# Attention products ahead of later groups' turns, another order on ScalarE, and spare turns on TensorE, in a two-layer expert kernel with a state scan

## The chip, the cores and the metric

The kernel runs on one core of a Trainium2 chip. The metric is device time in microseconds (us). The engines are TensorE (PE; its weight loads are shown apart as PEld), VectorE (DVE), ScalarE (ACT), GpSimd (POOL) and SyncE (SP), which issues most DMAs. They run on their own and wait for each other on semaphores that the kernel sets by hand.

## What is computed

2048 tokens of width 128 go through three blocks: a feed-forward block with attention-like product and experts, a state-space block (in the kernel "mamba"), and the same feed-forward block again.

```
x = L0_attn_x
x = x + 0.5 * _L0_ffn_ref(_layernorm(x), ln1_g, ln1_b, attn_w, ln2_g, ln2_b, gate_w, gate_proj, up_proj, down_proj)
x = x + _L0_attn_ref(_layernorm(x), W_in, conv_w, conv_b, A_log, D, W_x, W_dt, b_dt, W_out)
x = x + 0.5 * _L0_ffn_ref(...)

def _L0_ffn_ref(x, ...):
    h = x + jnp.einsum('bsh,oh->bso', _layer_norm(x, ln1_g, ln1_b), attn_w)
    t = _layer_norm(h, ln2_g, ln2_b).reshape(-1, H)
    logits = jnp.einsum('th,eh->te', t, gate_w)
    top_vals, top_idx = jax.lax.top_k(logits, TOP_K)
    rw = jax.nn.softmax(top_vals, axis=-1)
    ...
    return h + out.reshape(B, S, H)      # out: the two chosen experts of eight, weighted
```

## The kernel before

The 2048 tokens are 16 tiles of 128 rows (`NT`), in four groups of four tiles (`GT`, `NG`). All activations stay on the chip; everything is float32. The layer number is `r` (0 and 1).

**The front of an expert layer** runs from x to the routing plan. For each group g:

1. VectorE measures mean and variance of x (`measure_0`). ScalarE takes the square roots (`std_of`), plain and for the doubled norm. VectorE inverts them and writes `normed` (`normalise_twice`), and signals `rates_ready` and `normed_ready`.
2. ScalarE makes x0, the layer's own normalised input, in four activations (`x0_out`).
3. TensorE turns the four tiles of `normed` (`turn_group(k1, g)`): four transposes into bank 0 or 1, `turned`. ScalarE copies them with scale and bias to aT (`turned_1`), `turned_used`.
4. TensorE makes the attention sum of the group in bank 2 or 3: four products of aT with attn_w, and one 512 wide product of the identity with x0, which adds x0 (`attn_ready`). For the third and fourth group it waits until ScalarE has emptied the bank (`hid_ready`).
5. VectorE measures the sum in the bank (`measure_hid`); ScalarE takes the root and copies the sum to `hid` (`hid_out`); VectorE normalises it into `normed` (`normalise_hid`).
6. The second turn (`turn_group(k2, g)`), ScalarE's copy to tT (`turned_2`), and the router's products, 8 wide, into banks 4 to 7. ScalarE takes the logits, VectorE chooses two experts per token (`choose`), and builds the plan: which row goes where.

Each engine goes through its own list of these steps in the order in which the code is written, so the order of the lists decides who waits. On TensorE it is: turn 0, and then for each g: turn of group g+1, attention sum of g. On ScalarE it is: roots of groups 0, 1, 2; then x0 and copy of group 0; root of 3; x0 and copy of 1; of 2; output of hid 0; x0 and copy of 3; output of hid 1 and 2; copy of the second turn; and so on. On VectorE: measure 0, 1, normalise 0, measure 2, normalise 1, measure 3, normalise 2, 3, then the measurements of the sums, each followed by the normalisation of the group before. In layer 1, groups 0 to 2 were measured during the end of the scan.

**The expert loop** takes 39 steps (`STEPS`) of 128 gathered rows. GpSimd gathers the rows by indirect DMA once the plan is ready, TensorE turns them and makes gate, up and down products. Ahead of the loop TensorE runs 38 spare turns (`SPARE_TURNS`): transposes whose result nobody reads, in banks 4 and 5. In layer 0 the weights come in by DMA from the program's start; `small_in` counts the three small inputs ln_cols, attn_w and router_w, `consts` the constants that GpSimd writes, the identity last.

**The state block** lies between the two layers: projections, a convolution, and a scan of 64 steps in which TensorE turns drives (L1018) and adds transposed states (L1050).

Of the kernel before, what the change touches and what calls it, by code (L numbers as in the profile page):

```python
# [11 lines left out]
P = 128  # L12
D = 128
NT = 16
GT = 4
NG = NT // GT
# [30 lines left out]
C_ROWS = 3  # L47
POOL_RING = 4
ADD_LAG = 3
SPARE_TURNS = 38  # L50


# [16 lines left out]
def macaron(nc, a, out):  # L69
    ctx = ExitStack()  # L70
    with ctx:
        def sb(name, shape, dt=F32):
            return ctx.enter_context(nc.sbuf_tensor(name, shape, dt))
# [5 lines left out]
        bank = ctx.enter_context(nc.psum_tensor("bank", [P, 8, 512], F32))  # L79
        x = sb("x", [P, NT, D])  # L80
        normed = sb("normed", [P, NT, D])
# [10 lines left out]
        ident = sb("ident", [P, P])  # L92
# [427 lines left out]
        def _(eng):  # L520
            s = nc.scalar

            def std_of(k, g):
                now = slice(GT * g, GT * (g + 1))
                eng.wait_ge(var_ready, STAT_ORDER.index((k, g)) + 1)
                ins = s.activation(std[:, 0, now], mv[:, now, 1], ACT.Sqrt, bias=eps[:, 0:1])
                if k in (FFN_LN[0][0], FFN_LN[1][0]):
                    ins = s.activation(std[:, 1, now], mv[:, now, 1], ACT.Sqrt, bias=eps[:, 1:2], scale=1.0 + EPS)
                ins.then_inc(std_ready, 1)

            def turned_out(k, g, dst, scale, bias):

                n = NG * TURN[k] + g
                eng.wait_ge(turned, n + 1)
                s.activation(dst[:, bass.ts(g, GW)], bank[:, n % 2, :], ACT.Identity, bias=bias, scale=scale)\
                    .then_inc(turned_used, 1)

            def ffn(r):
                base = STEPS * r
                k0, k1, k2 = FFN_LN[r]  # L540

                def turned_1(g):
                    turned_out(k1, g, aT, ln_cols[:, 0:1], ln_cols[:, 1:2])

                def turned_2(g):
                    turned_out(k2, g, tT, ln_cols[:, 2:3], ln_cols[:, 3:4])

                def x0_out(g):
                    eng.wait_ge(rates_ready, NG * r + g + 1)
                    for j in range(GT * g, GT * (g + 1)):  # L550
                        ins = s.activation(x0[:, j, :], x[:, j, :], ACT.Identity, bias=centre[:, j:j + 1],
                                           scale=rstd[:, 0, j:j + 1])
                    ins.then_inc(x0_ready, 1)

                def hid_out(g):

                    std_of(k2, g)
                    s.activation(hid[:, GT * g:GT * (g + 1), :].rearrange("p t d -> p (t d)"), bank[:, 2 + g % 2, :], ACT.Copy)\
                        .then_inc(hid_ready, 1)

                for g in range(NG - 1):
                    std_of(k0, g)
                if r == 0:
                    eng.wait_ge(small_in, 16 * 3)
                x0_out(0)
                turned_1(0)
                std_of(k0, 3)
                x0_out(1)
                turned_1(1)
                x0_out(2)  # L570
                turned_1(2)
                hid_out(0)
                x0_out(3)
                turned_1(3)
                hid_out(1)
                hid_out(2)
                turned_2(0)
                hid_out(3)
                def take_logits(g):
                    eng.wait_ge(logits_ready, NG * r + g + 1)  # L580
                    s.activation(logits[:, GT * g:GT * (g + 1), :].rearrange("p t e -> p (t e)"), bank[:, 4 + g, 0:GT * NE], ACT.Copy)\
                        .then_inc(logits_taken, 1)

                for g in range(1, NG):
                    turned_2(g)
                    take_logits(g - 1)
                take_logits(NG - 1)
                eng.wait_ge(gap_ready, r + 1)
                s.activation(ew[:], gap[:], ACT.Exp).then_inc(ew_ready, 1)

                def silu(m):
                    eng.wait_ge(gate_ready, m + 1)
                    if m >= 2:
                        eng.wait_ge(mul_done, m - 1)
                    s.activation(sg[:, m % 2, :], bank[:, m % 2, :], ACT.Silu).then_inc(silu_done, 1)  # L595

                def weights(n):
                    m = base + n
                    e = eng.value_load(expert[0:1, n:n + 1], min_val=0, max_val=NE - 1)
                    if m >= W_RING:  # L600
                        eng.wait_ge(up_ready, m - W_RING + 1)
                    for k, whole in ((0, gate_w), (1, up_w)):
                        s.activation(w_now[n % W_RING][:, k, :], whole[:, bass.ds(e, 1), :].rearrange("p a n -> p (a n)"),  # L603
                                     ACT.Copy).then_inc(w_ready, 1)

                def diag_of(c):
                    ins = s.activation(diag[:, c, :], ident[:], ACT.Copy, scale=w[:, c // NT, c % NT:c % NT + 1])
                    if c == NA - 1:
                        ins.then_inc(diag_ready, 1)

                eng.wait_ge(plan_ready, r + 1)
                eng.wait_ge(big_in, 16 * 3 * (r + 1))
                for n in range(W_RING):
                    weights(n)
                for n in range(STEPS):
                    silu(base + n)
                    if n + W_RING < STEPS:
                        weights(n + W_RING)
                    if n == 2:
                        eng.wait_ge(weights_ready, r + 1)  # L620
                        s.activation(half_ident, ident[:], ACT.Copy, scale=0.5)
                    if 3 <= n < 3 + NA:
                        diag_of(n - 3)
# [6 lines left out]
            s.preload_act_table(ACT.Sqrt)  # L630
            eng.wait_ge(consts, 2)
            ffn(0)

            def begin_conv(g):
# [151 lines left out]
        def _(pe):  # L786
            t = nc.tensor

            def turn_group(k, g):
                n = NG * TURN[k] + g  # L790
                pe.wait_ge(normed_ready, n + 1)
                if n >= 2:
                    pe.wait_ge(turned_used, n - 1)
                for i in range(GT):
                    ins = t.transpose(bank[:, n % 2, bass.ts(i, P)], normed[:, GT * g + i, :], ident[:])  # L795
                ins.then_inc(turned, 1)

            def ffn(r):
                base = STEPS * r
                k1, k2 = FFN_LN[r][1:]  # L800
                turn_group(k1, 0)
                for g in range(NG):
                    if g + 1 < NG:
                        turn_group(k1, g + 1)
                    n = NG * r + g
                    pe.wait_ge(turned_used, NG * TURN[k1] + g + 1)
                    if n >= 2:
                        pe.wait_ge(hid_ready, n - 1)
                    for i in range(GT):
                        t.matmul(bank[:, 2 + g % 2, bass.ts(i, P)], aT[:, bass.ts(GT * g + i, P)], attn_w[:],  # L810
                                 start=(i == 0), stop=False, skip_group_check=True)
                    pe.wait_ge(x0_ready, n + 1)
                    t.matmul(bank[:, 2 + g % 2, :], ident[:], x0[:, GT * g:GT * (g + 1), :].rearrange("p t d -> p (t d)"),
                             start=False, stop=True, skip_group_check=True).then_inc(attn_ready, 1)
                turn_group(k2, 0)
                for g in range(NG):
                    if g + 1 < NG:
# [17 lines left out]
                for c in range(NA):  # L835
                    q, i = c // PAIR, c % PAIR
# [34 lines left out]
                                       start=(i == 0), stop=(i == NI - 1))  # L871
                    ins.then_inc(down_done, 1)

                for i in range(SPARE_TURNS):
                    t.transpose(bank[:, 4 + i % 2, 0:P], normed[:, i % NT, :], ident[:])

                pe.wait_ge(plan_ready, r + 1)
                pe.wait_ge(big_in, 16 * 3 * (r + 1))
# [29 lines left out]
                ins.then_inc(summed_ready, 1)  # L908

            pe.wait_ge(consts, CONSTS)  # L910
            pe.wait_ge(small_in, 16 * 3)
            ffn(0)
            for g in range(NG):
                residual(0, g)
# [169 lines left out]
            for m in range(MS):  # L1084
# [14 lines left out]
                if m + 1 < MS and not pool_weighs(m + 1):  # L1099
                    spread_c(m + 1)  # L1100
                if m >= ADD_LAG and (m - ADD_LAG) % NS != NS - 1:
                    add(m - ADD_LAG)
                if c > 0 and j == 1:
                    add(m - 2)
            for m in range(MS - ADD_LAG, MS):
                add(m)
# [415 lines left out]
```

## Time and profile before

| | |
|---|---|
| median of 3 runs | 566.88 us (565.21 to 570.31) |
| profiled execution | 567.15 us, its span 565.4 us |
| mean granted TensorE clock | 0.937 |
| busy: PE, DVE, ACT, POOL | 87%, 67%, 70%, 57% of the span |
| chain that ended last | PE 54%, DVE 22%, ACT 14%, issue 6% |

The profile is of one execution. Busy time is a share of the whole span; a stretch has its own limits, and those are read from the waits. A timeline row has the start, the time from the first start to the last end of the merged instructions, engine, line, operation, what is written and read, their count, and in brackets the idle time of the engine before them and who ended it. The granted clock is a share of full speed (2.4 GHz): 1.00 is full, 0.50 is 1.2 GHz. Where nothing was recorded it is shown as 1.00.

### The profile page before, as it was taken

The numbers are of one execution on the slowest core, as the hardware profiler recorded it, in microseconds if no ns is written. First come the engines' busy times: TensorE is split into PE (matmuls) and PEld (weight loads), VectorE is DVE, ScalarE is ACT, GpSimd is POOL, SyncE is SP. The second block draws the span as 40 slices with busy tenths as digits, with TensorE's granted clock in tenths as the row PEclk, the third lists the DMA queues.
The fourth block names the chain that finished last, engine by engine and source line by source line (L and its number), as shares of the span: only waits on it lengthen the run. The fifth ranks groups of instructions, "written<-read, shape, count | busy, mean of one in ns | idle before, by whom it ended". The sixth has DMA issues, their size and how long they took to land.

```text
span 565.4 us, 11457 instructions
## 1 busy us (share of the span) xinstructions
PE 489.6 (87%) x3706; PEld 433.9 (77%) x3706; DVE 381.6 (67%) x826; ACT 394.9 (70%) x747; POOL 321.6 (57%) x243
## 2 busy tenths in 40 slices
PE   3848999999998956878899799788785999999996
PEld 2748999999965526767678678677575999999984
DVE  7883444444429689999989989999786444444432
ACT  5717777777508899989889988892852677777720
POOL 2007777777320004999899888897002777677640
PEclk9959999999999986898989979999776999999999
DMA  8701111112040040334333423430840111111206
GB/s 311 296 35 44 48 48 47 45 48 46 17 150 1 10 83 11 114 95 114 84 97 92 106 95 93 106 100 20 330 191 11 48 51 50 36 50 50 42 8 223
DMA packets 24938, 48.71 MB, mean 86 GB/s; under 512 B 5870, under 2 KB 10291, under 8 KB 24114
## 3 DMA queue, kind: packets, MB, share of 16 engines
q1 hardware_dynamic: 19890, 38.66, 21.9%
q0 software_dynamic: 4992, 9.32, 6.1%
q8 instruction: 32, 0.52, 0.4%
q14 instruction: 24, 0.20, 0.1%
HBM read 40.36 MB, written 8.52 MB: 86 GB/s over the span
## 4 chain that ended last, share of the span: by engine, by line
PE 54%; DVE 22%; ACT 14%; issue 6%; DMA 2%; POOL 1%; SPq 1%; DVEq 0%; POOLq 0%; ACTq 0%
PE bank L858 25%; PE bank L869 12%; ACT up_w L735 5%; DVE hid L1424 4%; DVE aT L1424 2%; PE bank L1018 2%; DVE stats L1167 2%; DVE actT L1424 2%; PE bank L1025 2%; DVE normed L1178 2%; ACT bank L753 2%; PE bank L848 2%; DVE u L1372 1%; DVE tT L1433 1%; ACT act L753 1%
## 5 line engine op out<-in xcount | busy, mean ns | idle before, releaser
L443 POOL DMA_INDIRECT rows<-t_rows,source x78 | 80.0, 1025 | 111.7 <-DVE source L1300 80.7
L1307 DVE TENSOR_TENSOR actT<-bank,sg 128x512 f32<-128x512 f32 x78 | 53.9, 691 | 115.8 <-PE bank L858 113.8
L858 PE MATMUL bank<-tT,x 128*128 128x128 f32 x832 | 101.8, 275 | 1.8 <-DVE tT L1314 1.8
L451 POOL DMA_INDIRECT y_rows<-y_row,dest x78 | 78.0, 1000 | 42.7 <-DVE y_row L1322 23.5
L858 PEld LDWEIGHTS bank<-tT,x 128*128 128x128 f32 x832 | 97.1, 192 | 2.7 <-DVE tT L1314 2.7
L735 ACT ACTIVATE up_w<-gate_w,y_row 128x256 f32<-128x256 f32 x192 | 81.2, 495 | 3.9 <-PE bank L1018 3.8
L869 PE MATMUL bank<-down_w,actT 128*128 x624 | 82.6, 275 | 0.1
L1018 PE MATMUL bank<-ident,up_w 128*128 128x128 f32 x384 | 55.4, 293 | 26.8 <-DVE hid L1424 8.6
L869 PEld LDWEIGHTS bank<-down_w,actT 128*128 128x128 f32 x624 | 75.8, 192 | 0.4 <-issue 0.4
L595 ACT ACTIVATE sg<-bank 128x512 f32<-128x512 f32 x78 | 46.5, 597 | 36.6 <-PE bank L858 36.6
L1018 PEld LDWEIGHTS bank<-ident,up_w 128*128 128x128 f32 x384 | 47.2, 152 | 31.7 <-issue 31.0
L603 ACT ACTIVATE x<-gate_w 128x512 f32 x52 | 32.7, 630 | 40.5 <-DVE source L1300 22.3
L858 PE MATMUL bank<-tT,aT 128*128 128x128 f32 x416 | 50.7, 275 | 0.0
L858 PEld LDWEIGHTS bank<-tT,aT 128*128 128x128 f32 x416 | 48.5, 192 | 0.0
L477 POOL TENSOR_TENSOR dtu<-dt,u 128x1024 f32<-128x1024 f32 x3 | 7.1, 2376 | 58.9 <-DVEq L1396 58.9
L1314 DVE TENSOR_SCALAR tT<-bank,ln_cols 128x128 f32<-128x128 f32 x78 | 31.2, 402 | 13.0 <-PE bank L848 13.0
L491 POOL TENSOR_TENSOR x<-dtu,normed 128x1024 f32<-128x1024 f32 x16 | 37.8, 2360 | 0.0
L603 ACT ACTIVATE x<-up_w 128x512 f32 x52 | 31.9, 613 | 0.0
L753 ACT ACTIVATE act<-dt,a_col 128x1020 f32<-128x1020 f32 x24 | 27.3, 1137 | 4.6 <-DVE aT L1424 2.6
L753 ACT ACTIVATE sg<-dt,a_col 128x1020 f32<-128x1020 f32 x24 | 27.2, 1134 | 0.0
L795 PE MATMUL bank<-ident,normed 128*128 128x128 f32 x80 | 14.5, 316 | 14.6 <-DVE normed L1191 12.9
L1050 PEld LDWEIGHTS bank<-ident,tT 128*128 128x128 f32 x160 | 20.5, 157 | 8.5 <-issue 7.6
(212 smaller groups left out, 1036.9 us busy)
## 6 DMA issues: line engine op xcount, KB each, us to landing
c_row<-bc_rows SPq DMA_DIRECT2D x48, 256.0 KB, 3.3
gate_w<-in_gate_w SPq DMA_DIRECT2D x2, 2048.0 KB, 8.1
up_w<-in_up_w SPq DMA_DIRECT2D x2, 2048.0 KB, 12.5
down_w<-in_down_w SPq DMA_DIRECT2D x2, 2048.0 KB, 17.1
normed<-bc_rows SPq DMA_DIRECT2D x16, 256.0 KB, 4.4
t_rows<-normed SPq DMA_DIRECT2D x2, 1024.0 KB, 4.9
normed<-y_rows SPq DMA_DIRECT2D x8, 256.0 KB, 3.7
x<-y_rows SPq DMA_DIRECT2D x8, 256.0 KB, 4.6
```

Source lines behind the costliest of these rows:

```text
L443: g.indirect_dma_start(out=rows[:, b, :], out_offset=None, in_=t_rows, in_offset=bass.IndirectOffsetOnAxis(ap=source[:, n:n + 1], axis=0), ...
L451: g.indirect_dma_start(out=y_rows, out_offset=bass.IndirectOffsetOnAxis(ap=dest[:, n:n + 1], axis=0), in_=y_row[:, b, :], in_offset=None, ...
L491: g.tensor_tensor(drive[k % 2].rearrange("p (h t) -> p h t", h=NH), dtu[:, :, bass.ts(c, GW)], b_row[:, k % B_ROWS, :].unsqueeze(1).to_bro ...
L595: s.activation(sg[:, m % 2, :], bank[:, m % 2, :], ACT.Silu).then_inc(silu_done, 1)
L603: s.activation(w_now[n % W_RING][:, k, :], whole[:, bass.ds(e, 1), :].rearrange("p a n -> p (a n)"), ACT.Copy).then_inc(w_ready, 1)
L735: ins = s.activation(scaled[k % 2][:, i, :], dtu_turned[:, GT * c + i, :], ACT.Copy, scale=bc_turned[:, GT * c + i, m % NS:m % NS + 1])
L753: s.activation(out_v[:, :, :, 1:L], dt[:, :, bass.ts(c, GB), 1:L], ACT.Exp, scale=a_col[:, n:n + 1])\
L858: ins = t.matmul(bank[:, 2 * k + m % 2, bass.ts(i, P)], w_now[n % W_RING][:, k, bass.ts(i, P)], tile[:, n % TILES, :], start=True, stop=True)
L869: ins = t.matmul(bank[:, 4 + m % 2, 0:D], actT[:, m % 2, bass.ts(i, P)], down_w[:, bass.ds(e, 1), i, :].rearrange("p a n -> p (a n)"), sta ...
L1018: ins = t.transpose(slot_bank[m % 2][:, h, bass.ts(i, P)], scaled[k % 2][:, i, bass.ts(h, P)], ident[:])
L1307: v.tensor_tensor(actT[:, m % 2, :], bank[:, 2 + m % 2, :], sg[:, m % 2, :], ALU.mult).then_inc(mul_done, 1)
L1424: v.tensor_tensor_scan(out=state[m % STATES], data0=decays, data1=drives, initial=0.0, op0=ALU.mult, op1=ALU.add).then_inc(scan_done, 1)
```

## The change

Three things are changed in the front of the expert layers, and one in what the spare turns read.

- TensorE's list: a new `attention(g)` holds the sum of one group, and the order is now turn 0, sum 0, turn 1, turn 2, sum 1, turn 3, sum 2, sum 3.
- ScalarE's list of layer 0: root of group 2 comes behind the copy of group 0, root of group 3 behind the copy of group 1. Layer 1 keeps its order.
- Spare turns: 24 ahead of layer 0 (once the constants are there), 10 ahead of the first turn of layer 1, and 5 in both layers between turn 0 and sum 0.
- All spare turns, the 38 before the expert loop too, read the identity and write bank 6.

```diff
+FRONT_SPARE = 24
+BACK_SPARE = 10
+BETWEEN_SPARE = 5
 SPARE_TURNS = 38
...
-                for g in range(NG - 1):
-                    std_of(k0, g)
                 if r == 0:
+                    std_of(k0, 0)
+                    std_of(k0, 1)
                     eng.wait_ge(small_in, 16 * 3)
-                x0_out(0)
-                turned_1(0)
-                std_of(k0, 3)
-                x0_out(1)
-                turned_1(1)
+                    x0_out(0)
+                    turned_1(0)
+                    std_of(k0, 2)
+                    x0_out(1)
+                    turned_1(1)
+                    std_of(k0, 3)
+                else:
+                    for g in range(NG - 1):
+                        std_of(k0, g)
+                    x0_out(0)
+                    turned_1(0)
+                    std_of(k0, 3)
+                    x0_out(1)
+                    turned_1(1)
                 x0_out(2)
                 turned_1(2)
...
+            def spare_turns(n):
+
+                for i in range(n):
+                    t.transpose(bank[:, 6, 0:P], ident[:], ident[:])
+
             def ffn(r):
                 base = STEPS * r
                 k1, k2 = FFN_LN[r][1:]
+                if r == 1:
+                    spare_turns(BACK_SPARE)
                 turn_group(k1, 0)
-                for g in range(NG):
-                    if g + 1 < NG:
-                        turn_group(k1, g + 1)
+
+                def attention(g):
                     n = NG * r + g
                     pe.wait_ge(turned_used, NG * TURN[k1] + g + 1)
...
+                spare_turns(BETWEEN_SPARE)
+                attention(0)
+                turn_group(k1, 1)
+                turn_group(k1, 2)
+                attention(1)
+                turn_group(k1, 3)
+                attention(2)
+                attention(3)
                 turn_group(k2, 0)
...
-                for i in range(SPARE_TURNS):
-                    t.transpose(bank[:, 4 + i % 2, 0:P], normed[:, i % NT, :], ident[:])
+                spare_turns(SPARE_TURNS)
...
             pe.wait_ge(consts, CONSTS)
+            spare_turns(FRONT_SPARE)
             pe.wait_ge(small_in, 16 * 3)
             ffn(0)
```

TensorE's list at the start of the second layer, right behind the last products of the scan (`w_out`). `normed` is turned, `attn_w` is the sum's product, `x` with the identity is the addition of x0 (its buffer has the name x here). Before:

```order
L1122 MATMUL bank<-w_out,down_w 128x128 x3
L795 MATMUL bank<-ident,normed 128x128 [waits turned_used,normed_ready]
L795 MATMUL bank<-ident,normed 128x128 x3
L795 MATMUL bank<-ident,normed 128x128 [waits turned_used,normed_ready]
L795 MATMUL bank<-ident,normed 128x128 x3
L810 MATMUL bank<-attn_w,aT 128x128 [waits hid_ready,turned_used]
L810 MATMUL bank<-attn_w,aT 128x128 x3
L813 MATMUL bank<-x,ident 128x512 [waits x0_ready]
L795 MATMUL bank<-ident,normed 128x128 [waits turned_used,normed_ready]
L795 MATMUL bank<-ident,normed 128x128 x3
```

The same place in the changed kernel (L1149 is the old L1122, L807 the turns, L813 the spare turns, L828 and L831 the sum):

```order
L1149 MATMUL bank<-w_out,down_w 128x128 x3
L813 MATMUL bank<-ident 128x128 x10
L807 MATMUL bank<-ident,normed 128x128 [waits turned_used,normed_ready]
L807 MATMUL bank<-ident,normed 128x128 x3
L813 MATMUL bank<-ident 128x128 x5
L828 MATMUL bank<-attn_w,aT 128x128 [waits hid_ready,turned_used]
L828 MATMUL bank<-attn_w,aT 128x128 x3
L831 MATMUL bank<-x,ident 128x512 [waits x0_ready]
L807 MATMUL bank<-ident,normed 128x128 [waits turned_used,normed_ready]
L807 MATMUL bank<-ident,normed 128x128 x3
L807 MATMUL bank<-ident,normed 128x128 [waits turned_used,normed_ready]
```

The first sum now stands ahead of the second group's turn, and the third group's turn ahead of the second sum.

ScalarE's list at the start of the program, before. `std` are the roots (two activations a group), x with `gap_centre` is x0, aT is the copy of a turned group:

```order
L526 ACTIVATE std<-mv,eps 128x4 [waits var_ready,consts]
L528 ACTIVATE std<-mv,eps 128x4
L526 ACTIVATE std<-mv,eps 128x4 [waits var_ready]
L528 ACTIVATE std<-mv,eps 128x4
L526 ACTIVATE std<-mv,eps 128x4 [waits var_ready]
L528 ACTIVATE std<-mv,eps 128x4
L551 ACTIVATE x<-x,gap_centre,rstd 128x128 [waits rates_ready,small_in]
L551 ACTIVATE x<-x,gap_centre,rstd 128x128 x3
L535 ACTIVATE aT<-bank,ln_cols 128x512 [waits turned]
L526 ACTIVATE std<-mv,eps 128x4 [waits var_ready]
```

The same place in the changed kernel (L529 and L531 the roots, L554 x0, L538 the copy):

```order
L529 ACTIVATE std<-mv,eps 128x4 [waits var_ready,consts]
L531 ACTIVATE std<-mv,eps 128x4
L529 ACTIVATE std<-mv,eps 128x4 [waits var_ready]
L531 ACTIVATE std<-mv,eps 128x4
L554 ACTIVATE x<-x,gap_centre,rstd 128x128 [waits rates_ready,small_in]
L554 ACTIVATE x<-x,gap_centre,rstd 128x128 x3
L538 ACTIVATE aT<-bank,ln_cols 128x512 [waits turned]
L529 ACTIVATE std<-mv,eps 128x4 [waits var_ready]
L531 ACTIVATE std<-mv,eps 128x4
L554 ACTIVATE x<-x,gap_centre,rstd 128x128 [waits rates_ready]
```

One group's roots moved from ahead of the first x0 to behind the first copy.

## Rows read from the trace of the kernel before

**Rows 1.** Stretches: length, busy PE, PEld, DVE, ACT, POOL (count), PEclk, DMA share, GB/s

```profile
399.00:400.00 1.00, 0.62 (x4) 0.38 (x4) 0.97 (x8) 0.91 (x3) 0.00 (x0) 0.90 0.45 147
...
406.00:407.00 1.00, 1.00 (x8) 1.00 (x8) 0.94 (x5) 0.16 (x1) 0.00 (x0) 0.68 1.03 442
...
416.00:417.00 1.00, 0.99 (x9) 0.99 (x9) 0.96 (x5) 0.61 (x3) 0.00 (x0) 0.94 0.02 8
```

**Rows 2.** Timeline, front of the second layer

```profile
398.96 0.66 PE L795 MATMUL bank<-ident,normed 128*128 128x128 f32 x4 [1.98 <-DVE normed L1191]
...
401.46 1.12 PE L795 MATMUL bank<-ident,normed 128*128 128x128 f32 x4 [1.84 <-DVE normed L1191]
...
402.96 1.11 DVE L1191 TENSOR_SCALAR normed<-x,mv,rstd 128x128 f32<-128x128 f32 x4
...
406.03 0.89 DVE L1167 BATCH_NORM_STATS2 stats<-bank 128x6 f32<-128x128 f32 x4 [1.96 <-PE bank L813]
...
406.84 0.78 ACT L535 ACTIVATE aT<-bank,ln_cols 128x512 f32<-128x512 f32 x1 [1.92 <-PE bank L795]
...
413.45 0.88 DVE L1167 BATCH_NORM_STATS2 stats<-bank 128x6 f32<-128x128 f32 x4
```

**Rows 3.** Chain that ended last, second front: start, us, what

```profile
402.58 1.71 PE bank L810 x8
...
406.80 0.89 PE bank L810 x8
407.70 0.88 PE bank L813 x2
...
432.70 4.84 PE bank L875 x38
```

**Rows 4.** Timeline, front of the first layer

```profile
2.20 0.29 POOL L425 TENSOR_SCALAR_AFFINE_SELECT ident<-ident 128x128 f32<-128x128 f32 x1
...
3.98 0.43 SPq L333 DMA_DIRECT2D router_w<-in_router_w  x1
...
7.75 1.09 PE L795 MATMUL bank<-ident,normed 128*128 128x128 f32 x4 [7.75 <-DVE normed L1191]
...
12.52 0.19 DVE L1187 RECIPROCAL rstd<-std 128x8 f32<-128x8 f32 x1
...
19.07 0.29 ACT L526 ACTIVATE std<-mv,eps 128x4 f32<-128x4 f32 x1
...
19.99 1.13 PE L810 MATMUL bank<-attn_w,aT 128*128 128x128 f32 x8 [0.81 <-ACT hid L558]
...
22.01 0.89 DVE L1167 BATCH_NORM_STATS2 stats<-bank 128x6 f32<-128x128 f32 x4
```

**Rows 5.** Chain, first front: x0, copy of aT, root

```profile
9.31 1.54 ACT x L551 x4
10.85 0.67 ACT aT L535
11.52 0.19 ACT std L526
```

**Rows 6.** Timeline, choice of the experts in the second layer

```profile
420.60 0.37 DVE L1240 MAX8 top<-logits 128x8 f32<-128x8 f32 x4 [0.51 <-ACT logits L581]
...
422.30 0.37 DVE L1240 MAX8 top<-logits 128x8 f32<-128x8 f32 x4 [0.17 <-ACT logits L581]
```

**Rows 7.** DMA issues of the first 12 us: count, KB, us to landing

```profile
router_w<-in_router_w SPq DMA_DIRECT2D x1, 4.0 KB, 3.2
```

**Rows 8.** Two stretches of the scan, same columns as rows 1

```profile
259.90:263.20 3.30, 3.30 (x16) 3.25 (x16) 3.30 (x3) 3.30 (x7) 2.80 (x2) 0.50 0.28 95
263.30:266.60 3.30, 3.30 (x32) 3.30 (x31) 2.94 (x2) 2.65 (x7) 3.30 (x2) 1.00 0.46 102
```

**Rows 9.** TensorE by line, 259.9 to 263.2: count, busy us, mean ns

```profile
L1050 PE MATMUL bank<-ident,tT 128*128 128x128 f32 x8 | 2.0, 428 | 0.0
L1018 PE MATMUL bank<-ident,up_w 128*128 128x128 f32 x7 | 1.7, 420 | 0.0
```

## Prediction

> **What bounds the kernel now.** I read the chain of work that ended last first, then the granted TensorE clock microsecond by microsecond over the two fronts, and then the timeline of both fronts row by row. All durations are of the one profiled execution: span 565.4 us, 567.15 us with what lies around it, so 1.75 us outside. That is 0.27 above the median of the runs shown (566.88), and the runs shown lie between 565.21 and 570.31.
>
> The expert loops and the scan between them are not touched. The change lies in two stretches of some 25 us each: from the start of the program to the routing plan, and from the end of the scan (397 us) to the second plan. Three engines hand over to each other there. VectorE measures and normalises a group of four tiles, TensorE turns it, ScalarE copies the turned group out (aT), TensorE makes the attention sum (four products and one 512-wide addition of x0), VectorE measures that sum. ScalarE also has four long x0 activations of 1.54 us each on the chain [rows 5].
>
> In the second layer TensorE is at its low level in the middle of this. The granted clock falls inside the microsecond from 399 us and is back to full inside that from 406 [rows 1]. What TensorE did before the fall: one group of turns at 398.96, with 1.98 us of idle time ahead and 1.84 us behind [rows 2]. What this costs: a group of four turns takes 0.66 us at full clock (398.96) and 1.12 at the low one (401.46) [rows 2]. The four products take 1.71 us at the low clock and 0.89 at full; from their start at 402.58 it is 3.45 us until VectorE reads the sum at 406.03, against 2.02 us (19.99 to 22.01) at full clock [rows 2 to 4]. So VectorE waits 1.96 us for the first sum and ScalarE 1.92 us for the third group's turn [rows 2].
>
> In the first layer the records of the clock begin late and the view shows 1.00 where there is none; the durations say more. The first four turns, at 7.75, take 1.09 us [rows 4], as at the low clock in the second layer. So the first front starts low.
>
> **The change, second layer.** I walk it with these steps, all at full clock: group of turns to ScalarE 0.70 (0.66 and some 0.04 to hand over), TensorE free again after 4 x 0.112 = 0.45 (0.112 from eight products in 0.89); attention sum 1.77 until TensorE is free (0.89 + 0.88 [rows 3]) and 2.02 until VectorE reads; copy out 0.67 of ScalarE's time, x0 1.54, a deviation 0.19 [rows 5]; aT usable by TensorE about 0.81 after the copy's start (0.78 [rows 2] and the hand-over).
> - The 10 spare turns: 10 x 0.112 = 1.1 us, inside the 1.98 us of idle time before 398.96. The 5: 0.56 us, inside the 1.84 us after that group. Cost nothing; were the clock low, 15 x 0.214 (1.71 / 8 [rows 3]) = 3.2 us, of which at most some 0.1 sticks out behind aT.
> - First sum: aT is usable at 398.96 + 0.70 + 0.81 = 400.47. TensorE is free at 402.24, VectorE can read at 402.49. It is busy until 402.96 + 1.11 = 404.07 [rows 2], so it starts at 404.07 instead of 406.03.
> - Second group's turn, now behind that sum: 402.24, ScalarE at 402.94 (before: 401.46 + 1.16 = 402.62). This is what the new order costs, 0.3 us. Copy to 403.61, x0 to 405.15.
> - Third group's turn, now before the second sum: done by 403.5, hidden under that x0. So ScalarE copies the third group at 405.15 instead of 406.84: **1.7 us earlier**. From here ScalarE has no gap: output and x0 of the next groups follow as before, and the last attention sum, which waits for ScalarE's second output of hid, moves by the same 1.7. VectorE's fourth measurement (413.45 now [rows 2]) goes to 411.7. VectorE by itself would be ready at about 404.07 + 5 x 1.22 = 410.2 (1.22: one measurement or normalisation of a group; 1.11 for its four tiles [rows 2] and a tenth for the small operation ahead), so it isn't the bound.
> - Routing: the clock falls again inside the microsecond from 416 [rows 1], the router's products then hold up the logits, and VectorE waits 0.51 and 0.17 us [rows 6]. If everything is 1.7 us earlier and the fall stays where it was, three of four groups are through before it: **0.7 us** more.
>
> **First layer.** ScalarE leaves out the third deviation ahead of its first x0, but now meets the wait for three small inputs: the last, router_w, is issued at 3.98 and lands 3.2 us later, 7.2 us [rows 4, 7]. x0 then runs 7.26 to 8.80 (before: to 10.85 [rows 5]). The 24 spare turns start when the identity is made, 2.49 us [rows 4]: 24 x 0.214 = 5.1 us, to 7.7, just what is left until the first group at 7.75. Turned at low clock it reaches ScalarE at 7.75 + 1.12 + 0.04 = 8.91, at full at 8.45; I take 8.85. aT usable 9.66, deviation of group 2 to 9.91 (two activations, 2 x 0.19), x0 to 11.45. First sum on TensorE 9.66 to 11.43, second group's turn reaches ScalarE at 12.12: a wait of 0.7 that is new. Copy to 12.79, deviation of group 3 to 13.18. VectorE's last normalisation of the first norm wants that one: it starts at 13.26 instead of 12.52 [rows 4]. Its first measurement then starts at 14.60, its result reaches ScalarE at 15.97, hid out, x0, copy, hid out (0.67 + 1.54 + 0.67, and the last 0.92 to TensorE, as 19.07 to 19.99 [rows 4]) 19.77, fourth measurement 21.8 against 22.01 [rows 4]. So of almost 2 us by which ScalarE starts earlier, **0.2 us** are left: the rest goes into waits for turn and deviation.
>
> **The sum**: 0.2 + 1.7 + 0.7 = 2.6 us, 567.15 - 2.6 = 564.55. From the plan on nothing changes but the source of the 38 spare turns (the identity instead of normed, and one bank): the same instructions, so no cost.
>
> Bounds. Below: ScalarE's whole start gained in layer one (10.85 to 8.80, 2.05), VectorE's own limit in layer two (413.45 - 410.2 = 3.25), routing 0.7: 6.0 us, 561.2. Above: the slow rival, 569.4. I take the walk, as it is made of rows of the same operations.
>
> **Rivals.**
> *The spare turns don't keep or lift the clock* (the side that ends slower). Then both first sums run low, and the new order hurts, because the second group's turn stands behind the sum. Layer one: sum 9.7 to 13.1, turn reaches ScalarE at 14.28, deviation of group 3 at 15.34, fourth measurement at 23.95, 1.9 later than now. Layer two: sum 400.47 to 403.9, turn at 405.05, x0 to 407.26, copy at 407.3 instead of 406.84, about 0.3 later. 567.15 + 2.2 = 569.4. It decides if the clock is low from 9.7 to 13 and from 400 on. Against it: in the scan the clock was 0.50 from 259.9 to 263.2 with 16 matmuls, and 1.00 right after [rows 8]; by line these are turns on the identity (L1050, L1018 [rows 9]) and the tail of one spread. Turns alone brought it back.
> The Trainium skill ("TensorE: Matmul & The Clock Gate", Part 4: PE-mode transpose) has a rule that speaks for this rival: transposes don't count as busy work for the clock gate. By that rule the sum would be 569.4, by the row 564.5; the trace disagrees with the rule.
>
> *The clock falls during the routing in both layers.* The routing's turns and eight-wide products let it fall now too. If it falls sooner after the last sum, the 0.7 is not gained and the first layer, which now escapes, pays the same: 567.15 - 0.2 - 1.7 + 0.7 = 565.95. For it: in both layers it falls in this part, only at different distances from the last sum. Against: in the second layer the last sum moves away from the fall.
>
> *The 38 spare turns at the expert loop's door take the gain.* They already lie on the chain for 4.84 us [rows 3]. A turn costs 0.10 more at the low clock; eight more at low clock would be 0.8 us: 565.4. It is the same code, and only the place of the rise changes, so either sign is possible.
>
> *More than 1%*: 5.7 us would need nearly every bound at once.
>
> **How the numbers follow.** Forecast (562.8 to 565.4) 0.55; clock falling in the routing or late at the spare turns, 565.4 to 567: 0.25; turns that don't count, 567 to 570: 0.08; larger gain, down to 561.2: 0.12. Predicted 564.5, range 561.8 to 567.2. About 1% (5.7 us) is what a measurement of this kernel can tell from no change: faster 0.05, the far end of the larger gain; slower (above 572.5) 0.03, the slow rival with the scan made slower as well; within 0.92.
>
> **What would show it.** Granted clock 1.00 from 399 to the routing. ScalarE's third copy of aT about 1.7 us sooner after the scan's end, VectorE without its 1.96 us wait. In layer one turns of 0.45 to 0.6 us at the second group, the last normalisation of the first norm 0.7 us later than now, and the fourth measurement almost where it is. First sum low in either layer: the walk is wrong. The expert loops should not change; if they or the scan do, the cause is not here.

## The result, and the profile after

The changed kernel takes 565.78 us (median of 20 runs), the kernel before 567.43 (20 runs). The ratio is 0.9961, 95% interval 0.9942 to 0.998: a gain of some 2.2 us (1.1 to 3.3), against a forecast of 2.6. The ratio leaves out one run of the changed kernel, of 574.61 us, as an outlier. The profiled execution took 565.17 us with a span of 563.4; before it was 567.15 and 565.4.

The second front first, since the forecast has most of its gain there. The scan ended 1.01 us later in this execution (the first group of turns stands at 399.96 instead of 398.96 [rows 2]), so 1.0 is to be taken off each time here before it is compared with the kernel before. Windows of the changed kernel, columns as in [rows 1]:

```profile
399.00:400.00 1.00, 0.11 (x2) 0.04 (x1) 1.00 (x5) 1.00 (x4) 0.00 (x0) 1.00 1.09 213
406.00:407.00 1.00, 1.00 (x6) 0.47 (x5) 0.42 (x5) 1.00 (x3) 0.00 (x0) 1.00 0.99 426
418.00:419.00 1.00, 0.93 (x6) 0.93 (x6) 0.93 (x12) 0.21 (x2) 0.00 (x0) 0.67 1.02 383
```

The granted clock is 1.00 where it was 0.90 and 0.68 [rows 1]. It falls inside the microsecond from 418, in the routing. The timeline of the same stretch:

```profile
397.82 1.25 PE L813 MATMUL bank<-ident 128*128 128x128 f32 x10
...
399.96 0.66 PE L807 MATMUL bank<-ident,normed 128*128 128x128 f32 x4 [0.89 <-DVE normed L1218]
...
400.46 0.71 PE L813 MATMUL bank<-ident 128*128 128x128 f32 x5
...
401.49 1.16 PE L828 MATMUL bank<-attn_w,aT 128*128 128x128 f32 x8 [0.32 <-ACT aT L538]
...
403.99 0.78 ACT L538 ACTIVATE aT<-bank,ln_cols 128x512 f32<-128x512 f32 x1 [0.64 <-PE bank L807]
...
405.00 0.88 DVE L1194 BATCH_NORM_STATS2 stats<-bank 128x6 f32<-128x128 f32 x4
...
406.21 0.77 ACT L538 ACTIVATE aT<-bank,ln_cols 128x512 f32<-128x512 f32 x1
...
412.69 0.89 DVE L1194 BATCH_NORM_STATS2 stats<-bank 128x6 f32<-128x128 f32 x4 [0.35 <-PE bank L831]
```

In the time of the kernel before: the first sum starts at 400.48 (forecast 400.47), VectorE measures it at 403.99 without a wait (404.07), the third copy of aT starts at 405.2 (405.15) and the fourth measurement at 411.68 (411.7). The spare turns lie inside idle time, as forecast.

The first front:

```profile
2.54 4.18 PE L813 MATMUL bank<-ident 128*128 128x128 f32 x24 [2.54 <-POOL ident L428]
...
7.31 1.65 ACT L554 ACTIVATE x<-x,gap_centre,rstd 128x128 f32<-128x128 f32 x4 [0.48 <-DMA router_w<-in_router_w]
7.76 0.63 PE L807 MATMUL bank<-ident,normed 128*128 128x128 f32 x4 [1.04 <-DVE normed L1218]
...
12.17 0.78 ACT L538 ACTIVATE aT<-bank,ln_cols 128x512 f32<-128x512 f32 x1 [0.63 <-PE bank L807]
...
13.35 0.20 DVE L1214 RECIPROCAL rstd<-std 128x8 f32<-128x8 f32 x1 [0.72 <-ACT std L531]
...
21.84 0.89 DVE L1194 BATCH_NORM_STATS2 stats<-bank 128x6 f32<-128x128 f32 x4 [0.35 <-PE bank L831]
...
28.67 0.37 DVE L1267 MAX8 top<-logits 128x8 f32<-128x8 f32 x4
...
30.24 0.37 DVE L1267 MAX8 top<-logits 128x8 f32<-128x8 f32 x4
```

The 24 spare turns took 4.18 us, less than at the low clock alone (5.1), and the first real turns 0.63 instead of 1.09 [rows 4]. The full level is first recorded at 5.33 us here. That is early: in the other eight profiles of kernels with these 24 turns it is first recorded between 5.27 and 8.58 us, and the first group of turns took 0.63 to 1.04 us. The second copy of aT starts at 12.17 (forecast 12.12), VectorE then waits 0.72 us for the last deviation (new, forecast 0.7), and the fourth measurement is at 21.84 (21.8). The last two choices are 1.57 us apart, the first three 1.45: the clock is down there (25.81 to 42.87).

The whole span, cut at the same events. A plan is ready when its last small VectorE instruction on `source` ends; "middle" runs from the last down product of the first expert loop to the last `w_out` product of the scan. Times of the second front are counted from that last product, which is at 396.98 before and 397.99 after.

| us | before | after | gain |
|---|---|---|---|
| first front, fourth measurement starts | 22.01 | 21.84 | 0.17 |
| first plan ready | 41.82 | 41.78 | 0.04 |
| middle | 240.43 | 241.52 | -1.09 |
| second front, fourth measurement starts | 16.47 | 14.70 | 1.77 |
| second plan ready | 36.85 | 34.24 | 2.61 |
| second loop's first row turn | 40.59 | 38.04 | 2.55 |
| from there to the end | 127.85 | 127.39 | 0.46 |

Of the 2.0 us of span the fronts give 2.65 (0.04 and 2.61). The middle takes 1.09 back, the end gives 0.46, and the change touches neither.

### The profile page after: what moved, and what is told of

Its sections match the earlier page's. It is cut to its first block, busy times and chain, and to the rows that moved or that the text cites. A ratio compares the mean times of both kernels' runs of the same rounds, so it can differ in the third digit from the quotient of the medians.

```text
span 563.4 us, 11545 instructions
## 1 busy us (share of the span) xinstructions
PE 495.3 (88%) x3750; PEld 439.6 (78%) x3750; DVE 381.9 (68%) x826; ACT 395.4 (70%) x747; POOL 321.7 (57%) x243
## 4 chain that ended last, share of the span: by engine, by line
PE 57%; DVE 20%; ACT 11%; issue 6%; DMA 3%; SPq 1%; POOL 1%; DVEq 0%; POOLq 0%; ACTq 0%
PE bank L885 25%; PE bank L896 12%; DVE hid L1451 4%; PE bank L1045 4%; ACT up_w L747 3%; DVE aT L1451 2%; PE bank L1052 2%; DVE down_w L1451 2%; PE bank L1077 2%; PE bank L875 2%; DVE u L1399 1%; DMA x<-y_rows 1%; DVE normed L1205 1%; PE bank L1096 1%; DVE actT L1451 1%
## 5 line engine op out<-in xcount | busy, mean ns | idle before, releaser
L1451 DVE TENSOR_TENSOR_SCAN hid<-sg,bank 128x1024 f32<-128x1024 f32 x11 | 25.0, 2277 | 0.7 <-DVE dt L1422 0.2
```

The lines of the kernel that those rows point to most:

```text
L1451: v.tensor_tensor_scan(out=state[m % STATES], data0=decays, data1=drives, initial=0.0, op0=ALU.mult, op1=ALU.add).then_inc(scan_done, 1)
```

## Experiments

Seven kernels take the change apart, one runs it again, and three go beyond it. Ratios are to the kernel before, which ran on the same chip beside each.

**Order or spare turns?** The first kernel keeps all spare turns and ScalarE's new order, and gives TensorE its old order; the second keeps both new orders without spare turns at the front.

```diff
-                attention(0)
-                turn_group(k1, 1)
-                turn_group(k1, 2)
-                attention(1)
-                turn_group(k1, 3)
-                attention(2)
-                attention(3)
+                for g in range(NG):
+                    if g + 1 < NG:
+                        turn_group(k1, g + 1)
+                    attention(g)
```

> The change with TensorE's old order put back in both layers (turn of group g+1 ahead of the sum of g), all spare turns and ScalarE's new order kept. Theory A (the clock is what pays, the new order costs a little): the fourth measurement of the first layer starts at about 21.2 us (21.84 in the changed kernel, 22.01 before), and 21.6 us after the end of the scan in the second layer (22.05 in the changed kernel, 23.81 before); time about 1 us below the changed kernel, ratio to before about 0.994. Rival B (the order of the sums is what pays): the fourth measurement goes back to about 23.8 us after the scan, and the ratio to about 1.00.

```diff
-FRONT_SPARE = 24
-BACK_SPARE = 10
-BETWEEN_SPARE = 5
+FRONT_SPARE = 0
+BACK_SPARE = 0
+BETWEEN_SPARE = 0
```

> The change with the three new counts of spare turns set to 0, both orders kept. Theory A: the clock is low for both first sums; fourth measurement at about 23.9 us in the first layer and about 24.1 us after the scan in the second; time about 2.2 us above the kernel before, ratio 1.004. Rival B (the order pays without the clock): about 22 us in both places, ratio about 0.997.

| kernel | median us | ratio | fourth measurement, layer 0 / 1 | plan ready, layer 0 / 1 |
|---|---|---|---|---|
| old order, spare turns | 564.43 | 0.9945 [0.9922, 0.9968] | 21.06 / 14.16 | 40.85 / 34.63 |
| new orders, no spare turns | 569.38 | 1.0036 [1.0014, 1.0058] | 24.28 / 16.29 | 44.08 / 35.81 |
| changed (profile above) | 565.78 | 0.9961 [0.9942, 0.998] | 21.84 / 14.70 | 41.78 / 34.24 |

Timeline of the kernel with TensorE's old order, first front, then the second:

```profile
11.37 0.76 ACT L538 ACTIVATE aT<-bank,ln_cols 128x512 f32<-128x512 f32 x1
...
12.58 0.19 DVE L1211 RECIPROCAL rstd<-std 128x8 f32<-128x8 f32 x1
...
21.06 0.89 DVE L1191 BATCH_NORM_STATS2 stats<-bank 128x6 f32<-128x128 f32 x4 [0.35 <-PE bank L831]
...
404.60 0.77 ACT L538 ACTIVATE aT<-bank,ln_cols 128x512 f32<-128x512 f32 x1
...
418.52 0.37 DVE L1264 MAX8 top<-logits 128x8 f32<-128x8 f32 x4 [0.59 <-ACT logits L593]
```

The second copy of aT is 0.80 us earlier than in the changed kernel (11.37 against 12.17) and the wait for the last deviation is gone. Without spare turns the same two places read:

```profile
9.94 2.07 PE L828 MATMUL bank<-attn_w,aT 128*128 128x128 f32 x8 [1.11 <-ACT aT L538]
...
14.61 0.78 ACT L538 ACTIVATE aT<-bank,ln_cols 128x512 f32<-128x512 f32 x1 [2.81 <-PE bank L807]
...
15.79 0.20 DVE L1214 RECIPROCAL rstd<-std 128x8 f32<-128x8 f32 x1 [3.19 <-ACT std L531]
...
24.28 0.89 DVE L1194 BATCH_NORM_STATS2 stats<-bank 128x6 f32<-128x128 f32 x4 [0.35 <-PE bank L831]
...
408.61 0.78 ACT L538 ACTIVATE aT<-bank,ln_cols 128x512 f32<-128x512 f32 x1 [2.24 <-PE bank L807]
```

So the gain is not there without the spare turns, and the two new orders alone are a loss against the kernel before. The first layer is the slower rival of the prediction, 2.27 us late. The second is 0.18 us ahead of the kernel before at the fourth measurement and 1.04 at the plan, and no more than level at the first row turn of the loop (40.51 against 40.59), as the 38 turns ahead of it took 6.20 us: ```profile
435.49 6.20 PE L813 MATMUL bank<-ident 128*128 128x128 f32 x38
```

The prediction never walked TensorE's old order at full clock, where it is 0.8 and 0.5 us ahead in the two layers. (The times don't tell the two kernels with spare turns apart; the rows do.) In the second layer the old order's lead was gone at the plan, 34.63 against 34.24, because there the clock fell 3.3 us behind the fourth measurement instead of 5.7, and the last two choices waited 0.59 and 0.17 us for their logits.

**ScalarE's order in the first layer.** Old root order, the rest as changed (the `if r == 0` branch of the roots taken out again).

```diff
+                for g in range(NG - 1):
+                    std_of(k0, g)
                 if r == 0:
-                    std_of(k0, 0)
-                    std_of(k0, 1)
                     eng.wait_ge(small_in, 16 * 3)
```

> The change with ScalarE's old order in the first layer (three roots ahead of the first x0), all else kept. Theory A: x0 ends at 10.85 us again, the second group's turn stands behind a sum that starts two microseconds later; fourth measurement at 22.8 us, 1.0 later than in the changed kernel; ratio about 0.998. Rival C (the roots' order is worth nothing, as the chain waits elsewhere): 21.8 to 22.0 us, time as the changed kernel.

Ratio 0.9997 [0.9971, 1.0024], fourth measurement of the first layer at 24.45, 1.65 us later than the walk of that order gave (22.8). Its windows (columns as [rows 1]) and its timeline:

```profile
8.20:11.50 3.30, 0.96 (x9) 0.72 (x7) 3.17 (x21) 2.59 (x7) 0.00 (x0) 1.00 0.95 353
11.60:15.00 3.40, 3.35 (x10) 2.44 (x11) 2.39 (x11) 1.92 (x7) 0.00 (x0) 0.50 1.01 429
```

```profile
10.84 0.76 ACT L538 ACTIVATE aT<-bank,ln_cols 128x512 f32<-128x512 f32 x1
...
11.65 2.08 PE L819 MATMUL bank<-attn_w,aT 128*128 128x128 f32 x8 [2.49 <-ACT aT L538]
...
15.76 0.78 ACT L538 ACTIVATE aT<-bank,ln_cols 128x512 f32<-128x512 f32 x1 [2.24 <-PE bank L798]
```

The longer ScalarE list ahead of the first copy leaves TensorE idle for 2.49 us, and the clock is low right behind that gap: the sum runs low, with the second turn behind it. In the changed kernel the first sum starts 2.0 us sooner (9.67) and takes 1.16 us for the same products instead of 2.08, at full clock. The reordered roots thus go with a short gap on TensorE and a full clock; that the gap brings the clock down is read from this profile, as no run fills it. The full level was first recorded at 8.17 us here and at 5.33 in the changed kernel, so the moment of the rise differs too. The time says little: the interval overlaps that of the changed kernel.

**Are the 5 turns in between needed?** `BETWEEN_SPARE = 0`:

> The change without the five spare turns between the first group's turn and the first sum. Theory G (the 24 and 10 ahead are enough, idle gaps of 1.3 and 1.1 us don't bring the clock down): both fronts as in the changed kernel, 21.84 and 14.70 us, ratio 0.996. Rival H (each gap must be filled, as the 1.95 us gap with ScalarE's old order was not and the clock fell): the clock falls ahead of a first sum, and that front is 1.5 to 2.5 us later, ratio 0.999 or more.

Ratio 0.9983 [0.9958, 1.0009]; fourth measurements at 21.93 and 14.69, second plan at 34.21: in this profile they do nothing. TensorE is idle for 1.50 and 0.87 us ahead of the first sums, and these run at full clock. The time neither confirms nor excludes that.

```profile
9.76 1.16 PE L828 MATMUL bank<-attn_w,aT 128*128 128x128 f32 x8 [1.50 <-ACT aT L538]
...
401.65 1.16 PE L828 MATMUL bank<-attn_w,aT 128*128 128x128 f32 x8 [0.87 <-ACT aT L538]
```

**By layer.** Each kernel has the changed front (orders and spare turns) in one layer and the old one in the other. The edits are the pieces above under `if r == 0` or `if r == 1`.

> The first layer's front as before (both orders, no spare turns), the second layer's as in the change. Theory A: first layer 22.0 us, second 22.0 us after the scan, ratio 0.9965: the whole gain comes from the second layer. Rival D (the first layer gives half of it in executions whose clock lies otherwise): ratio about 0.998 and a first layer in the profile that ends later than 22.0.

> The first layer's front as changed, the second layer's as before (old order, no spare turns there). Theory A: fourth measurement of the first layer at 21.8 us, of the second 16.0 to 16.5 us after the last product; ratio to before 0.9995. Rival D (the first layer gives half of the gain in executions whose clock lies otherwise): ratio about 0.998.

Second layer only: 0.9989 [0.996, 1.0017]. First layer only: 0.9974 [0.9947, 1.0002]. Both centres miss what was expected (a gain mostly in the second), and neither interval parts from no change. The fronts in the profiles say more than the times. The changed second front reads 14.69 and 34.23 here too. The old second front reads 15.51 and 35.04 in the first-layer kernel, where it read 16.47 and 36.85 [rows 2]: there the clock came down 4.1 us behind the scan's end instead of 2.8, and for half as long. Windows of that kernel:

```profile
402.50:405.80 3.30, 2.93 (x13) 2.94 (x14) 2.91 (x14) 3.04 (x8) 0.00 (x0) 0.50 1.02 437
```

This allows one comparison of the two TensorE orders without spare turns at nearly the same clock: in the kernel with the new orders and no spare turns the clock came down 4.2 us behind the scan's end, for the same 3.4 us. Fourth measurement there, then in the first-layer kernel:

```profile
417.30 0.89 DVE L1194 BATCH_NORM_STATS2 stats<-bank 128x6 f32<-128x128 f32 x4 [0.35 <-PE bank L831]
```

```profile
413.90 0.89 DVE L1200 BATCH_NORM_STATS2 stats<-bank 128x6 f32<-128x128 f32 x4
```

Behind the scan's end these are 16.29 and 15.51, and the plans 35.81 and 35.04: TensorE's new order comes out 0.8 us later here as well.

And a start-up transfer costs the first-layer kernel half a microsecond in the first front; its timeline:

```profile
7.86 1.66 ACT L554 ACTIVATE x<-x,gap_centre,rstd 128x128 f32<-128x128 f32 x4 [1.15 <-DMA router_w<-in_router_w]
```

In the changed kernel that row starts at 7.31, and the fourth measurement is 0.58 earlier (21.84 against 22.42). What the second layer's front gains is thus not one number: 0.8 to 2.6 us at the plan, by where the clock falls in the old one. (The third profile with an old second front and nothing ahead of it, that of `identity_source` below, reads 16.55 and 36.88, like the kernel before.) How the mean gain splits between the layers stays open. So does what the executions without a profile add: of the 35 executions of the kernel before beside the first four experiments 12 took over 569 us, at mean granted clocks of 0.922 to 0.928, against 2 of the changed kernel's 32, and the one profile of the kernel before (0.937) is not of such an execution.

**The changed kernel again**, unedited, and the kernel before with only the **source of the 38 turns** changed:

> The changed kernel once more, nothing edited, as a second profile of the same code. Theory E (the middle, from the end of the first expert loop to the end of the scan's last product, took 241.5 us instead of 240.4 because the low clock of the scan lay otherwise in that execution, 44 us instead of 34): the middle differs again with the time at low clock, by about 0.12 us per us, and both fronts stay within 0.3 us of the first profile (21.84; 14.70 after the last product). Rival F (the changed front makes the middle longer): the middle stays at 241.5 whatever the clock. Ratio to before 0.996.

```diff
-                    t.transpose(bank[:, 4 + i % 2, 0:P], normed[:, i % NT, :], ident[:])
+                    t.transpose(bank[:, 6, 0:P], ident[:], ident[:])
```

> The kernel before with one edit: its 38 spare turns read the identity and write bank 6, as in the change. Walk: the same instructions, so nothing: ratio 1.000, first row turn 3.7 to 4.1 us behind the plan. Rival J (the source or the single bank is what changed the time): ratio 0.996 to 0.998, or the clock rising at another distance behind the start of these turns.

The repeat: 0.9958 [0.9932, 0.9985], second front 14.70 and 34.23 as before, but a middle of 240.41 us instead of 241.52. This row of each page holds the granted clock in 40 slices; before, changed, changed again:

```profile
PEclk9959999999999986898989979999776999999999
```

```profile
PEclk9959999999999986779889998979986999999999
```

```profile
PEclk9959999999999986898989979999977999999998
```

From the 17th slice on, in the scan, the first and third read 8989 and the second 7798. Over the middle the clock was at its low level for 34.1, 44.4 and 34.1 us. So the 1.09 us that the profile of the changed kernel lost in the scan varies from one execution of the same code to another and is not the change. It goes with the time at the low clock, but that is not all of it: at the same 34.1 us the middle took up to 241.7 us in other profiles. The last slice of the repeat reads 8. Its windows and timeline there:

```profile
556.70:560.10 3.40, 3.40 (x18) 3.40 (x18) 1.12 (x4) 0.00 (x0) 0.00 (x0) 0.50 0.38 113
```

```profile
556.19 3.35 PE L1164 MATMUL bank<-normed,dtu 128*128 128x128 f32 x16 [1.05 <-DMA x<-y_rows]
```

The last sum ran low, and the end took 129.34 us instead of 127.39. The source of the 38 turns makes no difference that can be seen: 1.0002 [0.9971, 1.0033].

**Beyond the change.** If the spare turns pay, the old order with spare turns in the routing too should be better; then fewer turns at the loop's door, and some between the last sums.

```diff
                     if g < NG - 1:
                         for i in range(ROUTER_SPARE):
                             t.transpose(bank[:, 7, 3 * P:4 * P], ident[:], ident[:])
```

With TensorE's old order and `ROUTER_SPARE = 3`:

> TensorE's old order with all spare turns, and three more spare turns behind each of the first three groups of router products (into columns of bank 7 that nobody reads). Theory A: VectorE's four choices follow each other at 1.45 us in both layers, the plans are ready at 40.8 us and 33.7 us after the last product (old order with spare turns: 40.85 and 34.63, there with waits of 0.9 us in the second layer); ratio 0.993 to 0.994. Rival I (the spare turns delay the next group's turn and with it the choices): spacing over 1.6 us in both layers, ratio 0.996 or more.

The same with `SPARE_TURNS = 30`:

> The best kernel so far (old order, spare turns in the fronts and in the routing) with 30 instead of 38 spare turns before the expert loops. If the 38 are what the first row turn waits for in executions where the clock rises late (4.70 us from plan to first row turn with no spare turns in the front, 3.74 to 4.1 elsewhere): the distance is 3.7 to 3.8 in the profile and the ratio falls to about 0.993. Rival K (the gather's landing sets it, and fewer turns let the clock fall again at the loop's start): the distance unchanged, ratio 0.994 or more.

And, on the first of the two, five turns (`TAIL_SPARE`) behind each of the first three sums at the end:

> The best kernel so far (old order, spare turns in the fronts and in the routing) with five more spare turns into bank 0 behind the first product of each of the first three groups of the last sum, where TensorE waits 0.6 to 1.3 us for rows. Theory L (the low clock from 556.7 us on in the second profile of the changed kernel, where the rest from the loop's start took 129.3 us instead of 127.4, comes from those waits): clock full to the end, rest 127.4 to 127.9 us, ratio about 0.992. Rival M (the turns only come in front of landed rows): rest above 128 us with the clock full, ratio above 0.994.

| kernel | median us | ratio | plan ready, layer 0 / 1 | first row turn, layer 1 | end |
|---|---|---|---|---|---|
| routing_spares | 564.42 | 0.9936 [0.9908, 0.9964] | 40.84 / 33.66 | 37.65 | 127.77 |
| fewer_before_loop | 563.18 | 0.9923 [0.9896, 0.9951] | 40.71 / 33.71 | 37.50 | 128.07 |
| tail_spares | 564.65 | 0.9941 [0.9911, 0.9971] | 41.36 / 33.70 | 37.63 | 128.01 |

Timeline of routing_spares, second layer:

```profile
416.43 0.37 DVE L1268 MAX8 top<-logits 128x8 f32<-128x8 f32 x4
...
417.87 0.36 DVE L1268 MAX8 top<-logits 128x8 f32<-128x8 f32 x4
...
419.32 0.37 DVE L1268 MAX8 top<-logits 128x8 f32<-128x8 f32 x4
...
429.48 5.49 PE L814 MATMUL bank<-ident 128*128 128x128 f32 x38
...
434.80 0.27 PE L876 MATMUL bank<-ident,rows 128*128 128x128 f32 x1
```

The choices are 1.45 us apart without a wait, where the old order alone waited 0.59 us, and the plan is 1.0 us earlier than that kernel's (33.66 against 34.63; 33.7 was expected). But the first row turn starts 3.99 us after the plan instead of 3.80, right behind the 38 turns. With 30:

```profile
429.08 4.26 PE L814 MATMUL bank<-ident 128*128 128x128 f32 x30
...
434.20 0.30 PE L876 MATMUL bank<-ident,rows 128*128 128x128 f32 x1 [0.86 <-DMA rows<-t_rows,source]
```

TensorE is done 0.86 us before the gathered rows are there, and only the gather is left in the way. This is the lowest ratio measured, 0.9923; its interval overlaps those of its neighbours, so no gain from the 30 is shown by the time, and in the rows the distance from plan to first row turn (3.79) is what other profiles with 38 turns have too (3.65 to 3.99 with spare turns in the front). The turns at the end brought no time: 0.992 was expected, 0.9941 came. Their profile has the clock at 1.00 through the last sum, which shows nothing for them, as eleven of the twelve profiles without such turns have that too.

## Why the prediction was right, and where it was not

The time (564.5 forecast, 565.78 measured) lies inside the range, and the forecast's mechanism is what the rows of the fronts show: 2.65 us forecast as 2.6. The time itself is not in the slice that the forecast called most likely (562.8 to 565.4) but in the next (565.4 to 567). That the sum came out so close is in part luck: it was walked on the profile that it is compared with, and another profile of the old second front leaves 0.8 us of its 2.6. The 1% that the prediction took as the limit of what can be told apart was too wide, as the intervals here are some 0.2 to 0.3% to each side. Step by step:

- *The spare turns cost nothing*: held. 10 and 5 turns lie in idle time (1.25 and 0.71 us), and the clock is full through the second front until the routing. The rival "the spare turns don't keep or lift the clock" fell. What it gave for a low clock came close in the first layer when the spare turns were left out, 24.28 against 23.95. It missed in the second, 16.29 against 16.47 before where it had 0.3 later; in that profile the clock came down 4.2 us behind the scan's end instead of 2.8. As for the transposes: with nothing on TensorE ahead but turns on the identity the first real turns take 0.63 us, without them 1.09. Turns lift the clock here. The rule of the Trainium skill ("TensorE: Matmul & The Clock Gate", Part 4: PE-mode transpose) by which they don't count as busy in the same way would give 569.4; the runs disagree with it.
- *Second layer 1.7 us*: held in the two profiles compared, 1.77, each step within 0.1.
- *Routing 0.7 us*: held, 0.84 at the plan. Its premise, that the fall stays where it was, held too (19.89 us behind the scan's end before, 20.35 after), but it is no fixed place: with TensorE's old order and spare turns it was 17.51.
- *First layer 0.2 us*: held at the fourth measurement (0.17) and failed behind it. The step left the routing there untouched, but the clock fell at 25.81 instead of 27.75, the last choice came 0.12 later, and 0.04 was left at the plan. That is the mechanism of the second rival ("the clock falls during the routing in both layers"), in the first layer alone and at 0.13 us instead of the 0.7 it had there.
- *The second group's turn costs 0.3*: this term was sized against a turn at the low clock. Against the old order at full clock it is 0.74 in the second layer (second copy of aT 6.00 against 5.26 us behind the scan's end), and 0.80 in the first. The forecast of the total doesn't depend on it, as the walk had the right times; the reading of where the gain comes from does. The "new wait of 0.7" in the first layer was in the walk, and was not followed to its conclusion, that the old order would not have it.
- *ScalarE's order*: the walk had it as a head start of 2 us that is eaten up. The profile without it shows more: TensorE's gap grows to 2.49 us, the clock is low behind it, and the front is 2.6 us later.
- *The expert loops and the scan don't change*: true of the code, not of one profiled execution. 1.09 us came and went there between two executions of the same code.
- *The 38 turns at the door*: no loss here (3.80 us from plan to first row turn, 3.74 before). There is one where the plan comes earlier or the turns run low: 3.99 in routing_spares, 4.70 without spare turns, where the 38 took 6.20 us.

## What to carry to other kernels

Where engines hand over to each other in short steps, price a new order at the clock that it will run at, and walk the old order at that clock too: here the reorder got the credit that belonged to the filler on TensorE. Idle time on TensorE that costs nothing by itself can cost through the clock; filler that reads and writes what is free already paid here where its end lay before the next real operand. Cut a span at events of the program before explaining it: here a stretch that the change doesn't touch hid 1.1 of the 2.65 us that the fronts gave.

## What the runs showed of the hardware

- Turns on the identity alone brought the clock up from the program's start: the first real turns take 0.63 us, against 1.09 without. When it rises varies: over nine profiles with the 24 turns the full level is first recorded at 5.3 to 8.6 us, and the first real turns take 0.63 to 1.04 us.
- A gap of 2.49 us on TensorE was followed by the low level; gaps of 1.50 and 0.87 us were not. A gap alone does not fix the moment: behind the scan, with 1.98 us idle ahead of the first turns in all four profiles without spare turns there, the low level began 2.8 and 3.0 us behind the scan's end in two and 4.1 and 4.2 in the others.
- The clock falls in the routing although TensorE is busy there: 0.93 of the microsecond in which it falls. Of the 26 fronts in the thirteen profiles, a choice comes late in the five in which it fell 3.3 to 4.0 us behind the start of the fourth measurement, and in none in which it fell 4.2 us or more behind. With three turns of 128 columns behind each group's products it fell 6.8 to 10.4 us behind (six fronts), without them 3.3 to 6.2.
- The same code had its clock low for 30.7 to 44.4 us of the middle, from one profile to another. Over the thirteen profiles the middle's length went up with it by some 0.07 us per us, and only loosely (correlation 0.61): at 34.1 us it took from 240.4 to 241.7 us.
